# A graph attention block: half of head 1 behind the edge counting, half of head 2 behind head 0's attention, and softmax denominators computed in columns

### What does this kernel compute?

```python
def gat_layer(x, W, a_s, a_d, b, edge_index, concat):    # layer 1: 8 heads of 768; layer 2: 1 head of 768
    h = (x @ W).reshape(n, H, C)                         # n = 512 nodes, 16896 edges, x is 512 x 768
    alpha_s = jnp.einsum('nhc,hc->nh', h, a_s)
    alpha_d = jnp.einsum('nhc,hc->nh', h, a_d)
    e = jax.nn.leaky_relu(alpha_s[src] + alpha_d[dst], 0.2)
    m = jax.ops.segment_max(e, dst, num_segments=n)
    e = jnp.exp(e - m[dst])
    denom = jax.ops.segment_sum(e, dst, num_segments=n)
    alpha = e / (denom[dst] + 1e-16)
    out = jax.ops.segment_sum(h[src] * alpha[:, :, None], dst, num_segments=n)
    ...
h = jax.nn.elu(gat_layer(x, W1, a_src1, a_dst1, b1, edge_index, True))
x = layernorm(x + gat_layer(h, W2, a_src2, a_dst2, b2, edge_index, True))
```

### Which lines change?

While counting, TensorE does all of B0 and half of B1 (12 half products in place of 16): the first four half products of head 0 advance together, block by block of x as it arrives, and the others come at eight places. The second half of B1 and the first half of B2 follow the counting, the second half of B2 follows A0. Row sums and maxima of heads 1 and 2 are made ahead of the scaling of the head before or during it; reloaded rows of heads 1 and 2 go to hl in place of h32. The denominators are made as columns of 128 (four small matmuls from the fp32 sums), 1 / (sum + EPS) is taken on 128 x 4 values, and four transposes and a ScalarE copy spread them to rb. ScalarE makes the ohs tiles of 53 blocks in place of 43.

```diff
@@ -23,8 +23,9 @@
...
-    X_AT = [11 + 7 * k for k in range(6)]
-    B_AT = [48 + 4 * i for i in range(8)] + [83 + 5 * i for i in range(8)]
+    FIRST = 6
+    B_AT = [18, 30, 42, 54, 72, 86, 100, 114]
+    B_OF = [(0, n) for n in range(4, 8)] + [(1, n) for n in range(4)]
...
@@ -40,15 +41,18 @@
...
-    RING = [("B", h, n) for h in range(EARLY) for n in range(8)] + [("A", 0, 4), ("A", 0, 5)]
-    for h in range(1, H):
-        RING += [("B", h, n) for n in range(8) if h >= EARLY]
+    RING = [("B", 0, n) for n in (0, 1, 4, 5, 6, 7)] + [("B", 1, n) for n in range(8)] + [("B", 2, n) for n in range(4)]
+    RING += [("A", 0, 4), ("A", 0, 5)] + [("B", 2, n) for n in range(4, 8)]
+    RING += [("as", 2, 0), ("den", 1, 0)] + [("A", 1, c) for c in range(FT)]
+    RING += [("r2", 2, 0), ("r1", 2, 0), ("den", 2, 0)] + [("A", 2, c) for c in range(FT)]
+    for h in range(EARLY, H):
+        RING += [("B", h, n) for n in range(8)]
         RING += [("as", h, 0), ("r2", h, 0), ("r1", h, 0), ("den", h, 0)] + [("A", h, c) for c in range(FT)]
     RING += [("as", H, 0), ("r2", H, 1), ("r1", H, 1), ("tail", 0, 0), ("tail", 1, 0)]
     RING_AT = {use: i for i, use in enumerate(RING)}
 
     def on_act(j):
-        return j % 8 in ((2, 6) if j < 52 else (2, 4, 7))
+        return j == 1 or j >= 14 and j % 16 in (1, 3, 5, 8, 10, 12, 14)
...
@@ -450,74 +454,69 @@
...
-            for j in range(OHR):
-                if on_act(j):
-                    one_hot(j)
             for j in range(EJ):
-                if j in X_AT:
-                    high_x(X_AT.index(j))
-                    high_w1(0, X_AT.index(j))
-                if j - 1 in B_AT:
-                    h, n = divmod(B_AT.index(j - 1), 8)
+                if FIRST <= j < FIRST + FT:
+                    high_x(j - FIRST)
+                    high_w1(0, j - FIRST)
+                if j == 23:
+                    for t in range(2):
...
+                        high_h(0, t)
+                if j - OHR - 1 in B_AT:
+                    h, n = B_OF[B_AT.index(j - OHR - 1)]
                     evict_B(h, n // 2, n % 2)
                     if h == 0 and n % 2:
...
+            scaled_as(0, 8)
             evict(len(GROUPS) - 1)
 
...
+            for t in (2, 3):
+                evict_B(1, t, 0)
+                evict_B(1, t, 1)
 
...
+                    evict_B(2, 0, u // 2 - 1)
             scores(0, 0, 0, NT, ring_bank("r2", 0, 0), (), 2, head_2)
-            evict_B(2, 3, 0)
-            high_sum(0)
-            high_w2(0, 3)
-            evict_B(2, 3, 1)
+            evict_B(2, 1, 0)
+            high_w2(0, 0)
+            high_w2(0, 1)
+            evict_B(2, 1, 1)
...
             for h in range(H):
-                if 0 < h < EARLY:
...
-                    scores(h, h, 0, NT, ring_bank("r2", h, 0), (gl_value(h - 1, FT - 1), (s_g, FT * h)), 3 * h + 2)
-                    if h == 1:
-                        high_h(1, 2)
-                        high_h(1, 3)
-                    high_sum(h)
+                if h == 1:
+                    scaled_as(1, 16)
+                    high_h(1, 0)
+                    high_h(1, 1)
+
+                    def head_2(u):
+                        if u in (2, 4):
+                            evict_B(2, 3, u // 2 - 1)
+                    scores(1, 1, 0, NT, ring_bank("r2", 1, 0), (gl_value(0, FT - 1), (s_g, FT)), 5, head_2)
+                    high_h(1, 2)
...
+                    scaled_as(2, 24)
+                    scores(2, 2, 0, NT, ring_bank("r2", 2, 0), (gl_value(1, FT - 1), (s_g, 2 * FT)), 8)
...
@@ -531,21 +530,27 @@
...
-                    high_sum(h)
+                reciprocals(h)
...
                 high_g(h, FT - 1)
+                if h == 0:
+                    evict_B(2, 2, 1)
...
@@ -682,15 +695,13 @@
...
-            def low_sum(h):
-                e.wait_ge(s_smh, h + 1)
-                e.tensor_tensor(gl[:, 0, :], L[:, 0, :] if h else y2[:, :], gh[:, 0, :].bitcast(f32), ALU.subtract).then_inc(s_sml, 1)
-
-            def reciprocals(h, bank):
+            def reciprocals(h):
+
                 e.wait_ge(s_den, h + 1)
-                e.tensor_scalar(rb[:, :], bank[:, :], EPS, None, ALU.add).then_inc(s_rb0, 1)
+                sums = ring_bank("den", h, 0)[:, 0:2 * NT].rearrange("p (d c) -> p d c", c=2)[:, :, 0]
+                e.tensor_scalar(dcl[:, :], sums, EPS, None, ALU.add).then_inc(s_rb0, 1)
                 e.wait_ge(s_rb0, h + 1)
-                e.reciprocal(rb[:, :], rb[:, :]).then_inc(s_rb, 1)
+                e.reciprocal(dcl[:, :], dcl[:, :]).then_inc(s_rc, 1)
...
@@ -723,55 +734,63 @@
...
-            for j in range(OHR):
+            for j in range(EJ):
+                if FIRST <= j < FIRST + FT:
+                    low_x(j - FIRST)
+                    low_w1(0, j - FIRST)
+                if j in (24, 30, 43, 67):
+                    t = (24, 30, 43, 67).index(j)
+                    if t == 0:
+                        wait_abc(0)
+                        e.wait_ge(s_xl, FT)
+                    e.wait_ge(s_h32, 2 * t + 2)
+                    sums_h(0, t, h32[:, t % 2, :], abc[:, 0, :, :])
+                    low_h(0, t)
+                if j in (99, 127):
+                    t = (99, 127).index(j)
+                    if t == 0:
+                        wait_abc(1)
+                    e.wait_ge(s_h32, 8 + 2 * t + 2)
+                    sums_h(1, t, h32[:, t, :], abc[:, 1, :, :])
+                if j in range(36, 36 + 6 * FT, 6):
+                    low_w1(1, (j - 36) // 6)
+                if j in range(78, 78 + 6 * FT, 6):
+                    low_w1(2, (j - 78) // 6)
+                if j in (41, 73, 95, 121):
+                    accumulate((41, 73, 95, 121).index(j))
                 one_hot(j)
-            for j in range(EJ):
...
-                if j - 2 in B_AT[1::2]:
-                    h, t = divmod(B_AT[1::2].index(j - 2), NT)
-                    if t == 0:
...
-                    low_w1(2, 5)
-                if j + OHR < EJ:
-                    one_hot(j + OHR)
...
             maxima(0, 0, NT, ring_bank("as", 0, 0))
+            e.wait_ge(s_h32, 14)
+            sums_h(1, 2, h32[:, 0, :], abc[:, 1, :, :])
             scores(0, 0, 0, NT, ring_bank("r1", 0, 0), 3)
             e.wait_ge(s_sd, 2)
             e.tensor_tensor(y2[:, :], y2[:, :], rb[:, :], ALU.add).then_inc(s_sd, 1)
-            low_sum(0)
             low_P(0, 1, 0, N)
             low_P(0, 3, 0, N)
+            e.wait_ge(s_h32, 16)
+            sums_h(1, 3, h32[:, 1, :], abc[:, 1, :, :])
+            wait_abc(2)
+            e.wait_ge(s_h32, 18)
+            sums_h(2, 0, h32[:, 0, :], abc[:, 0, :, :])
 
             for h in range(H):
+                if h == 1:
+                    scores(1, 1, 0, NT, ring_bank("r1", 1, 0), 6)
+                    for t in (2, 3):
...
@@ -779,22 +798,13 @@
...
-                    low_sum(h)
-                    if h == 1:
-                        wait_abc(2)
-                        for t in range(2):
-                            e.wait_ge(s_rel[t], 48)
-                            sums_h(2, t, h32[:, t, :], abc[:, 0, :, :])
-                reciprocals(h, ring_bank("den", h, 0))
+                reciprocals(h)
+                if h == 0:
+                    maxima(1, 0, NT, ring_bank("as", 1, 0))
+                    e.wait_ge(s_h32, 20)
+                    sums_h(2, 1, h32[:, 1, :], abc[:, 0, :, :])
...
@@ -1025,11 +1031,24 @@
                     broadcast(bank, r12[:, i, :], range(lo, hi))
 
             def denominators(h):
+
                 bank = take("den", h, 0)
-                e.wait_ge(s_smh, h + 1)
-                e.matmul(bank[:, :], oner[:, 0:1].broadcast_to([128, 128]), gh[:, 0, :], start=True, stop=False)
-                e.wait_ge(s_sml, h + 1)
-                e.matmul(bank[:, :], oner[:, 0:1].broadcast_to([128, 128]), gl[:, 0, :], start=False, stop=True).then_inc(s_den, 1)
+                if h == 0:
+                    e.wait_ge(s_amx, NT)
+                    e.wait_ge(s_cst, 3)
+                e.wait_ge(*((s_sm, 3 * h) if h else (s_sd, 3)))
+                for d in range(NT):
+                    ds = slice(128 * d, 128 * d + 128)
+                    m = e.matmul(bank[:, 2 * d:2 * d + 2], L[:, 0, ds] if h else y2[:, ds], oner[:, 0:2].bitcast(f32),
+                                 start=d == 0, stop=True, skip_group_check=True)
+                m.then_inc(s_den, 1)
+
+            def reciprocals(h):
+
+                e.wait_ge(s_rc, h + 1)
+                for d in range(NT):
+                    m = e.transpose(ring_bank("den", h, 0)[:, 128 * d:128 * d + 128], dcl[:, d:d + 1].broadcast_to([128, 128]), idn[:, :])
+                m.then_inc(s_rt, 1)
 
             def stage_A(h, c):
                 bank = take("A", h, c)
@@ -1045,6 +1064,8 @@
                     if c == 0:
                         e.wait_ge(s_hl, NT * h + t + 1)
                     m = e.matmul(bank[:, :], hl[:, t, cs], Ph[:, t, :], start=False, stop=t == NT - 1)
```

(142 more changed lines are left out.)

113 lines of the change are left out of this document (36 added, 77 removed).

### What did one profiled run look like?

The page is one execution under the profiler, slowest core; times in us unless marked ns, Lnnn a source line. Parts: engine busy times, 40 slices in busy tenths (PEclk is TensorE's granted clock), DMA queues, the critical chain, the costliest instruction groups (busy, mean ns, idle before and its releaser), DMA issues.

```text
span 700.0 us, 9207 instructions
## 1 busy us (share of the span) xinstructions
PE 645.6 (92%) x3378; PEld 547.9 (78%) x3388; DVE 535.4 (76%) x903; ACT 325.1 (46%) x552; POOL 246.2 (35%) x152
## 2 busy tenths in 40 slices
PE   7779999999698776999999999999999999999866
PEld 3357777797586565899889988988898899888755
DVE  8968886967978975767597759774977597759886
ACT  7736654362543523444444535453535353525272
POOL 0000000311462635024922492348235813634450
PEclk9999999999899988999999999999999999999969
DMA  8302231522051450012231332133112312600002
GB/s 308 107 22 69 68 91 68 181 68 91 0 180 45 133 178 7 1 45 70 84 120 45 91 97 85 45 91 120 62 52 84 91 46 67 226 5 19 0 1 91
DMA packets 21308, 56.98 MB, mean 81 GB/s; under 512 B 2448, under 2 KB 2704, under 8 KB 21264
## 3 DMA queue, kind: packets, MB, share of 16 engines
q1 hardware_dynamic: 21264, 56.40, 25.5%
HBM read 51.67 MB, written 4.72 MB: 81 GB/s over the span
## 4 chain that ended last, share of the span: by engine, by line
PE 67%; DVE 22%; ACT 4%; issue 3%; POOL 3%; DMA 1%; SPq 0%; ACTq 0%; DVEq 0%
PE O L1067 19%; PE R L991 9%; PE R L994 9%; PE R L988 8%; PE R L1041 4%; PE R L1044 4%; PE R L1047 4%; PE O L1005 4%; DVE ohd L592 3%; DVE junk L624 2%; DVE L L708 2%; DVE ohs L594 2%; DVE gl L712 2%; PE R L1010 1%; DVE W1l L616 1%
## 5 line engine op out<-in xcount | busy, mean ns | idle before, releaser
L906 POOL TENSOR_TENSOR W2l<-Wr,W2h 128x768 fp32r<-128x768 f32 x48 | 98.0, 2044 | 347.7 <-ACT W2h L373 347.7
L991 PE MATMUL R<-W1l,xTh 128*128 128x384 f32 x352 | 118.8, 337 | 5.5 <-DVE W1l L616 5.5
L988 PE MATMUL R<-W1h,xTh 128*128 128x384 f32 x352 | 120.0, 341 | 0.0
L994 PE MATMUL R<-W1h,xTl 128*128 128x384 f32 x352 | 118.3, 336 | 0.0
L624 DVE CUSTOM_DVE_ANT_0 junk<-h,abc 128x768 bf16<-128x768 f32 x64 | 63.8, 996 | 32.7 <-ACT h L386 30.8
L1067 PE MATMUL O<-W2h,gh 128*128 128x512 f32 (+1 forms) x384 | 81.1, 349 | 5.1 <-ACT W2h L373 5.1
L1067 PE MATMUL O<-W2l,gh 128*128 128x512 f32 (+1 forms) x384 | 77.9, 339 | 0.2 <-POOL W2l L906 0.2
L1067 PE MATMUL O<-W2h,gl 128*128 128x512 f32 (+1 forms) x384 | 76.6, 335 | 0.0
L1041 PE MATMUL R<-Ph,hh 128*128 128x512 f32 x176 | 70.3, 399 | 2.4 <-DVE rb L691 1.3
L991 PEld LDWEIGHTS R<-W1l,xTh 128*128 128x128 f32 x352 | 66.2, 188 | 7.3 <-DVE W1l L616 6.8
L386 ACT COPY h<-R 128x384 f32<-128x384 f32 x64 | 30.6, 478 | 88.4 <-PE R L994 87.6
(11 more groups left out here) (144 smaller groups left out, 1112.2 us busy)
## 6 DMA issues: line engine op xcount, KB each, us to landing
Wr<-in_W SPq DMA_DIRECT2D x95, 384.0 KB, 3.2
abc<-in_as SPq DMA_DIRECT2D x8, 384.0 KB, 4.9
abc<-in_ad SPq DMA_DIRECT2D x8, 384.0 KB, 5.6
h_rows<-h SPq DMA_DIRECT2D x8, 384.0 KB, 2.6
h<-h_rows SPq DMA_DIRECT2D x8, 384.0 KB, 3.1
xin<-in_xT SPq DMA_DIRECT2D x6, 256.0 KB, 6.2
xr<-in_x SPq DMA_DIRECT2D x1, 1536.0 KB, 6.8
out<-res SPq DMA_DIRECT2D x4, 384.0 KB, 2.3
```

Source lines behind the costliest of these rows:

```text
L906: e.tensor_tensor(W2l[:, m % N2, :], Wr[:, n, :], W2h[:, m % N2, :].bitcast(f32), ALU.subtract).then_inc(s_w2l, 1)
L988: e.matmul(bank[:, 0:HALF], xTh[:, f, xs], hi[:, ws], start=f == 0, stop=False)
L991: e.matmul(bank[:, 0:HALF], xTh[:, f, xs], lo[:, ws], start=False, stop=False)
L994: m = e.matmul(bank[:, 0:HALF], xTl[:, f, xs], hi[:, ws], start=False, stop=f == FT - 1)
```

### How fast was the old version?

| what | before |
|---|---|
| median of 3 runs | 703.29 us |
| profiled execution, its own time | 701.74 us |
| its span | 700.0 us |
| TensorE busy | 645.6 us (92%) |
| VectorE busy | 535.4 us (76%) |
| ScalarE busy | 325.1 us (46%) |
| GpSimd busy | 246.2 us (35%) |
| last counting matmul starts | 128.0 us |
| chain that ended last | TensorE 67%, VectorE 22%, ScalarE 4%, issue 3%, GpSimd 3%, DMA 1% |

### What did the forecast say?

TensorE was taken to bound the kernel from about 300 us on, with the gains before that. Sum: 703.3 - 15 (idle time and clock) - 5 (counting) - 1.5 (reciprocal waits) + 4 (added work) = 686 us, range 677 to 698.

### Faster or slower?

The kernel now needs 3.2% less time.

| what | before | after |
|---|---|---|
| median | 703.07 us (4 runs) | 680.92 us (4 runs, 678.64 to 682.82) |
| ratio, 95% interval | | 0.9682 [0.9648, 0.9716] |
| profiled execution, its span | 701.74, 700.0 us | 680.98, 679.2 us |
| TensorE busy | 645.6 us (92%) | 647.4 us (95%) |
| VectorE busy | 535.4 us | 485.5 us |

The stage starts are read off the timelines. A half product (18 matmuls) takes 3.15 us, so the four that left the counting are 12.6 us. The difference of the spans, 20.8 us, is therefore 22.9 - 12.6 = 10.3 us in the counting, 15.1 us from there to head 3 (166.2 us before; 163.7 after with 12.6 more work in it), less 4.6 us from head 3 on. In that middle part TensorE was idle for 24.6 us before and is for 8.7 us now.

The account below looks back on a forecast made before the run.

Parts of the forecast that it names:

- Of the 20.7 us of idle time and lost clock I take back 15: Between 225 and 275 us: moved half products and earlier sums recover 15 of TensorE's 20.7 us lost.
- 1.5 us at the reciprocals: Small waits around the reciprocals: 1 or 2 us more gained, entered in the sum as 1.5.
- Splitting x as it lands lets TensorE work earlier; I take 5.: In the counting, 25 to 50 us: earlier TensorE work recovers 5 of 9.4 us of idle time and lost clock.
- The net at 0.5 us a head, 4 us in all.: Each head: added transposes and small fp32 products, in place of two wide ones, cost TensorE 0.5 us, 4 in all.
- From about 300 us on it never idles.: From about 300 us on: TensorE bounds the kernel and never idles, so the change acts before that.
- The way to a slower kernel: Up to 260 us: VectorE sets the pace, moved half products are pure addition, 711 us; chance of over 0.3% slower 0.07.

### Why the prediction came close, and which term was off

The prediction was 686 us with a range of 677 to 698; the time is 680.9 us, 22.2 us (3.2%) less than before.

**The main cause.** Between the end of counting and head 3's product TensorE was idle for 24.6 us and is for 8.7 us, because head 1's and head 2's row sums, maxima and scores, which VectorE and ScalarE make one after another, are now made while TensorE has other work. Call head 0's attention product A0, its share of the second layer's product C0, and so on. Before, TensorE stood still for 6.6 us inside C0, for head 1's maxima, and for 17.0 us between A1 and A2, for W2h, head 2's row sums, head 1's sum and its scaling. Now C0 to A1 takes 26.5 us in place of 35.0, and A1 to A2 53.5 in place of 66.4. In the latter stage VectorE was busy for 52.3 us and is for 31.4: row sums, maxima and a 3.35 us reciprocal left it.

What pays for it are the four half products of head 2 (each 128 rows by 384 columns, 18 matmuls, 12.6 us in all) between A0 and C0. They run while VectorE and ScalarE make head 0's scaling and elu and head 1's scores: C0 begins at 169.8 us, and the last score row that it needs ends at 170.4. With the half products behind C0 the kernel took 702.4 us, no better than before; about 12 us of that are the uncovered chain, the remainder row sums of head 2 that came late in that variant, and the clock. With head 1's maxima after the elu it took 689.4 us, of which 5.7 us lie between C0 and A1. With the long reciprocals and the matmuls for the first sums inside A0 it took 684.9. These three overlap and don't add up. No run puts head 2's row sums and maxima back between A1 and A2: that the 12.9 us of that stage come from them is read from the waits and VectorE's load, and not shown by an experiment. The second cause is in the counting: with the first four half products one after another as the splits are made, not together, the kernel took 689.2 us against 680.2.

**"Of the 20.7 us of idle time and lost clock I take back 15", and 1.5 us at the reciprocals.** From the end of counting to head 3's product 15.1 us were gained, which is the forecast less the work added in heads 0 to 2. The mechanism was right, but that the number came out so well is in part luck. The 20.7 us are those from 225 to 275 us, the stage from A1 to A2, and that stage gave 12.9 us. Another 8.5 us came from the stage from C0 to A1, with its wait of 6.6 us at a clock of 0.86 (175 to 200 us), which the prediction doesn't count; and 6.3 us were lost ahead of A0, from A0 to C0 and from A2 on. The 20.7 us were also set too high: the lost clock of 1.8 + 4.8 us is taken over the whole 50 us, with the idle time in it; over the busy time it is 1.4 + 3.1 us, an estimate from 19.29 and 16.56 us at 0.93 and 0.81.

**"Splitting x as it lands lets TensorE work earlier; I take 5."** This is the term that was mis-sized (5 us forecast, 10.3 measured), and its reason was half wrong. The counting of the edges gained 10.3 us beyond the 12.6 us of half products that were moved out of it. That x is split early gives nothing: 24 blocks later the kernel took 680.2 us. With the first half products together, TensorE has twelve matmuls to run in place of three for each block of x and W1 that VectorE splits; one by one, counting ended 7.7 us later, in part because VectorE then stood before a full ring of one-hot tiles for 7.6 us. Half products one by one behind the splits were not tried. The prediction counted TensorE's idle time alone; before the change VectorE also lost 19.8 us in the counting waiting for TensorE, a wait that it took no account of, and now 2.1:

```profile
DVE ohd L592 <- PE O L1005: 19.8, 12, 3.0
```

That is a row of VectorE's waits from 0 to 130 us of the kernel before. The whole counting, before and after (busy us of TensorE, its weight loads, VectorE, ScalarE, GpSimd):

```profile
0.00:128.40 128.40, 113.25 (x543) 75.79 (x554) 105.06 (x293) 75.58 (x142) 1.41 (x8) 0.99 0.35 109
```

```profile
0.00:105.50 105.50, 97.25 (x473) 62.96 (x483) 98.24 (x276) 84.19 (x159) 1.40 (x8) 1.00 0.40 133
```

Of the 22.9 us that the counting became shorter, 16.1 are idle time of VectorE (23.3 to 7.3) and 6.8 are its work: ten one-hot tiles of the edges' sources (ohs) that went to ScalarE (2.8 us) and four row sums that now come later (3.8 us). The prediction named VectorE as the limit but gave its load no price. With the ten tiles back on VectorE, counting ended 2.7 us later.

**"The net at 0.5 us a head, 4 us in all."** This price was half of what was measured. A head from 3 on takes 1.0 us more (69.47 against 68.45), in all 4.6 us from head 3 to the end, where 0.5 us for each of these five heads makes 2.5. With the denominators by rows that part took 405.8 us in place of 410.0, so 4.2 us are the columns. That 4 in all is near 4.6 is chance, as the 4 stood for eight heads. The term left small was the sums' fp32 matmuls: they take 0.8 us of TensorE where two wide ones took about 0.5. The four transposes take 0.36 us from start to start, less than the 0.52 in the prediction. That makes 0.7 of the 1.0 us.

The counting was 5.3 us better than forecast and the heads from 3 on 2.1 us worse, so the two misses partly cancel in the total.

**"From about 300 us on it never idles."** That holds to 650 us. In the last 50 us of the kernel before TensorE was idle for 14.7 us, and after the change for 14.8 us in its last 79. The change didn't touch it.

**The way to a slower kernel** (VectorE sets the pace up to 260 us and the sums made early delay head 0's outputs) is not what happened, but it was near: VectorE's chain has no room between A0 and C0, and each of the three variants that lengthened or uncovered it lost 4.0 to 21.5 us.

### What carries over to other kernels?

When an engine waits for a serial chain of the others, put independent work of the chain's own length there and shorten the chain as well; then read on the timeline whether both end together. Where one engine prepares operands block by block and the other must use them at once, let several accumulations advance with each block: here one by one cost 7.7 us of the counting. Where two engines feed each other through a ring, look at the waits of both: here the forecast from TensorE's idle time alone was 5 us, and 10.3 came. And price a shortcut such as the column reciprocals per stage: here the long form cost 3.7 us of VectorE where the chain was waited for, and the short one cost 4.2 us where TensorE was full.

### What did the runs show of the hardware?

The same kind of VectorE instruction (L719) took 0.75 us with GpSimd idle and about 2.2 us when GpSimd was already at work. In the changed kernel, VectorE's timeline and under it GpSimd's:

```profile
204.24 0.75 DVE L719 SCALAR_TENSOR_TENSOR L<-L,b1s 128x512 f32<-128x512 f32 x1
...
206.62 2.08 DVE L717 TENSOR_SCALAR L<-L 128x512 f32<-128x512 f32 x1
...
211.24 2.22 DVE L719 SCALAR_TENSOR_TENSOR y<-y,b1s,L 128x512 f32<-128x512 f32 x1
```

```profile
206.46 1.95 POOL L910 TENSOR_TENSOR W1l<-Wr,W1h 128x768 fp32r<-128x768 f32 x1 [2.54 <-ACT W1h L367]
210.95 1.96 POOL L910 TENSOR_TENSOR W1l<-Wr,W1h 128x768 fp32r<-128x768 f32 x1 [2.54 <-ACT W1h L367]
```

L717 took 2.08 us here and 0.42 us with GpSimd idle. The slow ones end 0.3 to 0.6 us after GpSimd's subtraction does. VectorE's maxima, which read one operand from PSUM, kept their 0.69 us beside the same subtractions of GpSimd (190.1 to 192.9 us). The Trainium skill, page "SBUF — State Buffer", section "SBUF: two separate sides", says that a VectorE instruction with two SBUF inputs, or in a mode that uses both of its ports, and a GpSimd instruction that reads SBUF exclude each other for the whole instruction. The trace agrees in all of these rows. Each collision adds about 1.5 us to VectorE's work on head 1's elu; no run here moved the splits of W1 and W2 away from it, so what that costs the kernel is not shown.

The idle stretches cost twice: in the variant with the half products behind C0 the mean granted clock was 0.80 from 150 to 175 us, a mix of its levels of 2.4 and 1.2 GHz. C0 stood still for 9.5 us of that stretch, and eight 128x256 matmuls right behind the wait took 2.77 us in place of 1.58.
